# Attention loop: another order of context chunks, and output units 0 and 1 evicted by ScalarE and added by GpSimd

### What is the reference?

```python
def _dequant_matmul(x, qw, scales):          # 4-bit codes, one scale per 128 rows and column
    w = (qw.astype(jnp.float32) - 8.0) * jnp.repeat(scales, 128, axis=0)
    return x @ w

q = rope(dequant_matmul(z, qw_q, scales_q))   # 32 heads of 128, z = layernorm(x)
k = rope(dequant_matmul(z, qw_k, scales_k))   # 8 heads, each shared by 4 query heads
v = dequant_matmul(z, qw_v, scales_v)
scores = where(causal, q @ k.T / sqrt(128), min)
ctx = softmax(scores) @ v                     # all in float32
x = x + dequant_matmul(ctx, qw_o, scales_o)
```

### What was edited?

`SPARED` goes from unit 5 to units 0 and 1, each with a spare buffer. The score tile of place 5 moves to place 4. The chunks of batch 0 stand at places 9, 10, 10, 11 (before: 9, 10, 11, 11), those of batch 1 at 15, 17, 18, 19 (before: 15, 16, 17, 17). The places of the split, of some weight conversions, of the key's swap and of the value's turn become constants with new values.

```diff
-S_PLACE = (0, 1, 2, 3, 5, 6, 7, 8)
-PV_AT = {9: (0, (0,)), 10: (0, (1,)), 11: (0, (2, 3)), 15: (1, (0,)), 16: (1, (1,)), 17: (1, (2, 3))}
-HI_AT = {12: 0, 18: 1}
-LO_AT = {13: 0, 19: 1}
+S_PLACE = (0, 1, 2, 3, 4, 6, 7, 8)
+PV_AT = {9: (0, (0,)), 10: (0, (1, 2)), 11: (0, (3,)), 15: (1, (0,)), 17: (1, (1,)), 18: (1, (2,)), 19: (1, (3,))}
+HI_AT = {12: 0, 19: 1}
+LO_AT = {12: 0, 19: 1}
+C_WO = 11
+C_KV0 = 8
+C_SWQ = 10
+C_WQ = 15
+C_SWK = 15
+C_WKV = 15
+T_V = 17
+C_V = 17
+F_K = 1
...
-SPARED = (5,)
+SPARED = (0, 1)
...
-        spare = sb("spare", [P, TOK])
+        spares = [sb(f"spare{i}", [P, TOK]) for i in range(len(SPARED))]
+        spare = spares[0]
...
-                        if i == 13 and has_q and not (last and j == REP - 2):
+                        if i == C_WQ and has_q and not (last and j == REP - 2):
...
-                            due(act, spare_added, spare_c.at(g, k))
-                            scaled_copy(spare, i % 2, sc_o[:, (g * REP + j) * KT + n:(g * REP + j) * KT + n + 1],
+                            due(act, spare_added, spare_c.at(g, k - len(SPARED) + 1))
+                            scaled_copy(spares[SPARED.index(n)], i % 2, sc_o[:, (g * REP + j) * KT + n:(g * REP + j) * KT + n + 1],
                                         unit_c.at(g, at[j, "O", n][0] + 1))
-                        if i == 15 and not last and j == 1:
+                        if i == C_SWK and not last and j == 1:
...
-                        if i == 16 and not last and j % 2 == 1:
+                        if i == C_WKV and not last and j % 2 == 1:
...
-                        if i == 5 and j == 2 and not last:
+                        if i == F_K and j == 2 and not last:
                             finish_k(g + 2, kT[:, 1 - par, :])
...
-                pool.tensor_tensor(acc[:, n, :], acc[:, n, :], spare[:], ALU.add).then_inc(spare_added, 1)
+                pool.tensor_tensor(acc[:, n, :], acc[:, n, :], spares[SPARED.index(n)][:], ALU.add).then_inc(spare_added, 1)
...
-                        if i == 16 and j == REP - 1 and not last:
+                        if i == T_V and j == REP - 1 and not last:
                             turn_v(kv_acc, g * 2 + 2, tile_c.at(g, REP * len(TILES)),
```

More of the change, by code:

```diff
@@ L463, in emit @@
                                            accum_out=total[:, n:n + 1]).then_inc(exp_done, 1)
-                        if i == 11:
+                        if i == C_WO:
                             due(act, unit_done, unit_c.at(g, at[j - 1, "O", KT - 1][0] + 1 if j else 0))
                             convert(w_o, raw_o, ld_o, (g * REP + (j + 1)) * 16, w_o_ready)
-                        if i == 8 and ("K", 0) in units.values():
+                        if i == C_KV0 and ("K", 0) in units.values():
                             scaled_copy(kv_acc, 0, sc_k[:, (g + 1) * KT:(g + 1) * KT + 1],
                                         unit_c.at(g, at[j, "K", 0][0] + 1))
-                        if i == 8 and ("V", 0) in units.values():
+                        if i == C_KV0 and ("V", 0) in units.values():
                             due(act, kT_ready, g + 2)
@@ L475, in emit @@
                                         unit_c.at(g, at[j, "V", 0][0] + 1))
-                        if i == 10 and has_q:
+                        if i == C_SWQ and has_q:
                             u, v_n, _ = at[j, "Q", KT - 1]
@@ L487, in emit @@
                             act.activation(ctx_hi[:, hp, b * S:(b + 1) * S], pv[:], ACT.Copy).then_inc(hi_done, 1)
-                        if i == 17 and not last and j == REP - 1:
+                        if i == C_V and not last and j == REP - 1:
                             copy_v(v[:, 1 - par, :], g * 2 + 3)
```

### What did one profiled run look like?

How to read it: one execution, slowest core, us unless ns; L and a number is a source line. 1 busy time by engine, 2 the same in 40 slices (tenths; PEclk the granted TensorE clock), 3 DMA queues, 4 the chain that set the end, 5 groups by cost and what they waited for, 6 DMA issues and landing times. The chain is left out here.

```text
span 1790.7 us, 21054 instructions
## 1 busy us (share of the span) xinstructions
PE 1586.8 (89%) x6880; PEld 1046.3 (58%) x6880; DVE 1356.7 (76%) x2078; ACT 914.7 (51%) x1686; POOL 578.1 (32%) x463
## 2 busy tenths in 40 slices
PE   4899999999999999999999988767899767888999
PEld 3466666666666666666666655465455446445444
DVE  7688788788788788788788867586578578678881
ACT  3345455455455455455554453233458776567630
POOL 2246346446446446446446444210110100000000
PEclk9999999999999999999999999979889855898999
DMA  5001101101102102101101000050634200000121
GB/s 183 24 25 59 36 25 59 36 24 59 36 24 59 36 24 59 36 25 59 36 24 48 24 25 23 18 190 37 129 74 69 91 1 1 1 36 1 47 77 41
DMA packets 30963, 84.20 MB, mean 47 GB/s; under 512 B 6006, under 2 KB 7304, under 8 KB 30600
## 3 DMA queue, kind: packets, MB, share of 16 engines
q1 hardware_dynamic: 30856, 82.87, 15.8%
HBM read 70.27 MB, written 12.58 MB: 46 GB/s over the span
## 5 line engine op out<-in xcount | busy, mean ns | idle before, releaser
L518 DVE SCALAR_TENSOR_TENSOR acc<-pj,sc_o,acc 128x1024 f32<-128x1024 f32 x232 | 293.8, 1278 | 89.4 <-PE pj L649 86.1
L628 POOL TENSOR_TENSOR prob<-prob,inv_total 128x512 f32<-128x512 f32 (+3 forms) x256 | 189.6, 745 | 385.4 <-DVE inv_total L560 385.4
L518 DVE SCALAR_TENSOR_TENSOR q_acc<-pj,sc_q,q_acc 128x1024 f32<-128x1024 f32 x224 | 286.2, 1278 | 34.5 <-PE pj L649 29.3
L649 PE MATMUL pj<-ctx_hi,w_o 128*128 128x512 f32 x528 | 237.1, 449 | 25.5 <-ACT spare L407 12.3
L649 PE MATMUL pj<-zT_hi,w_q 128*128 128x512 f32 x512 | 225.6, 441 | 4.0 <-PEq L81 3.1
L649 PE MATMUL pj<-ctx_lo,w_o 128*128 128x512 f32 x528 | 207.9, 394 | 0.0
L461 ACT ACTIVATE prob<-ps,low_max 128x512 f32<-128x512 f32 (+3 forms) x256 | 134.1, 526 | 144.4 <-DVE low_max L553 144.3
L649 PE MATMUL pj<-zT_lo,w_q 128*128 128x512 f32 x512 | 204.5, 399 | 0.0
L703 PE MATMUL ps<-kT,qT 128*128 128x512 f32 (+3 forms) x512 | 185.7, 445 | 10.5 <-ACT prob L461 10.5
L727 PE MATMUL pv<-probT,v 128*128 128x512 f32 (+3 forms) x512 | 169.5, 433 | 0.0
L649 PEld LDWEIGHTS pj<-ctx_hi,w_o 128*128 128x128 f32 x528 | 99.1, 188 | 110.5 <-DVE acc L518 43.0
(11 more groups left out here) (338 smaller groups left out, 3141.0 us busy)
## 6 DMA issues: line engine op xcount, KB each, us to landing
raw_o<-in_w_o SPq DMA_DIRECT2D x33, 512.0 KB, 3.6
raw_q<-in_w_q SPq DMA_DIRECT2D x32, 512.0 KB, 3.6
x_ring<-qk_kept SPq DMA_DIRECT2D x64, 128.0 KB, 5.1
ln_x<-in_x SPq DMA_DIRECT2D x8, 512.0 KB, 6.9
raw_kv<-in_w_k SPq DMA_DIRECT2D x8, 512.0 KB, 3.6
raw_kv<-in_w_v SPq DMA_DIRECT2D x8, 512.0 KB, 4.6
x<-in_x SPq DMA_DIRECT2D x8, 512.0 KB, 6.6
x_kept<-x SPq DMA_DIRECT2D x8, 512.0 KB, 2.9
```

The source lines that it names most:

```text
L518: dve.scalar_tensor_tensor(out=dst, in0=pj[slot][:], scalar=scale, in1=dst, op0=ALU.mult, op1=ALU.add).then_inc(evac_v, 1)
L628: pool.tensor_tensor(prob[:, k % PROBS, 0:w], prob[:, k % PROBS, 0:w], inv_total[:, n:n + 1].to_broadcast([P, w]), ALU.mult).then_inc(norm ...
L649: ins = pe.matmul(pj[slot][:, b * S:(b + 1) * S], lhs, part[:, b * S:(b + 1) * S], start=n == 0, stop=n == 1)
```

### How long did it take before?

| | before |
|---|---|
| time, median of 3 (lowest to highest) | 1805.98 us (1798.77 to 1807.09) |
| span of the profiled execution | 1790.7 us |
| that execution's own time | one of the three above; the page doesn't say which |
| TensorE matmul busy | 1586.8 us (89%) |
| VectorE busy | 1356.7 us (76%) |
| ScalarE busy | 914.7 us (51%) |
| GpSimd busy | 578.1 us (32%) |
| attention loop, 567 to 834 us (267 us): TensorE, VectorE, ScalarE, GpSimd busy | 255.55, 216.19, 136.16, 132.72 us |
| mean eviction of an output unit in the loop: VectorE, ScalarE | 1278 ns, 1115 ns |
| granted TensorE clock in that stretch | 1.00 of full speed |

### What happened to the run time?

Run time went down by 1.2%.

| | before | after |
|---|---|---|
| time, median of 4 | 1804.31 us (1798.77 to 1807.09) | 1777.45 us (1773.02 to 1784.01) |
| ratio, 95% interval | | 0.9881 [0.9859, 0.9903] |
| span of the profiled execution (its time after: 1773.02 us) | 1790.7 us | 1771.0 us |
| TensorE matmul, VectorE, ScalarE, GpSimd busy | 1586.8, 1356.7, 914.7, 578.1 us | 1577.3, 1327.5, 947.1, 653.1 us |
| attention loop, first score matmul to first matmul of its last unit | 1062.64 us | 1034.99 us |

The ratio and its interval are as recorded; the quotient of the two medians in the table is 0.9851.

The account below looks back on a forecast made before the run. TensorE sets the attention loop's pace, and its waits for a projection buffer can be won. 0.5 + 0.16 + 0.3 = about 0.95 us x 32 slots = 30 us, from 1806 to 1776 us, range 1761 to 1802.

Parts of the forecast that it names:

- the largest term: Before output unit 7: its 0.60 us wait for ScalarE's eviction of unit 5 goes, counted as 0.5 us a slot.
- a unit plus a chunk: Before units 3, 5, 6 and 7: a context chunk now stands there, so VectorE's 1278 ns evictions are covered.
- Unit 2, 0.16 us a slot: Output unit 2 no longer waits for unit 0, which goes to ScalarE without VectorE's backlog: 0.16 us a slot.
- unit 1's wait for the key/value eviction: Before output unit 1: this wait stays, as that eviction is not touched; no gain counted.
- Chunk 2, 0.3 us a slot: Batch 0's chunk 2 at place 10 covers part of the 6.7 us wait for turned probabilities: 0.3 us a slot.
- The way to end slower: Last chunk, copy and subtraction at place 19 delay VectorE; first score tiles hold TensorE 0.7 us: about 1828 us; slower: 0.13.
- GpSimd's idle time: GpSimd takes one more add of 2395 ns per slot, beside 104.7 us idle before its present adds.
- Behind the loop: After the attention loop: nothing changes, with the clock at full speed as before.

Follow-up runs that it names:

- the new order alone: Changed kernel with all its new places, but only unit 5 evicted by ScalarE, as before the change (SPARED = (5,)): 1790.1 us, ratio 0.9953.
- the new evictions alone: Changed kernel with all places of the kernel before, so only SPARED = (0, 1) with its two spare buffers is new: 1805.82 us, ratio 1.0045.

### Why the prediction came out near, and which of its steps did not hold

The loop has 32 slots, one for each query head and four (0 to 3) to a group; a slot has 20 places. The prediction counted from 1806 us and gave 1776 us, as 0.95 us saved in each slot. Measured were 1777.45 us, a ratio of 0.9881 [0.9859, 0.9903], and the trace shows the attention loop 27.7 us shorter, 0.86 us a slot; its first seven groups, at a granted clock of 1.00 in both executions, won 0.78 us a slot. The direction and the largest term were right; the other terms were not all the ones that made the total. That 1776 and 1777.45 us lie so close is partly luck. The kernel before took 1797.52 and 1798.21 us (medians) when it was timed again, and the ratio stands for some 21 us (an estimate, 1.2% of 1798) in place of the forecast 30: a start that was too high and a saving that was too large offset each other.

**The main cause.** TensorE sets the pace of the loop, and the time came out of its waits for a projection buffer and for a probability tile. The largest part is the stop before the last output unit, number 7, whose buffer was still being emptied of unit 5 with unit 6 alone between them: 0.54 to 0.60 us in every slot. In the changed kernel two context chunks (matmuls over 128 keys each) stand between them too, and the stop is gone. The prediction had 0.5 us, from unit 5's eviction on ScalarE, and that step held. It holds through the two parts of the change together. With the new order alone the kernel took 0.9953 of the time before, because units 0 and 1 queued up on VectorE and the third output unit then came 0.6 to 0.8 us later after unit 1 than in the changed kernel. With the new evictions alone it took 1.0045: the last unit waited just as long as before, now for VectorE, and the fourth lost 0.33 us behind a weight conversion on ScalarE. The two together took 0.9881. In the first seven groups the order alone gives 5.1 us and the evictions alone cost 4.0 us; together they give 21.7 us.

**The chunks hide the eviction.** The prediction said that VectorE's evictions of 1278 ns fit under a unit plus a chunk. With batch 1's chunks put back before units 4 and 5, the last unit waited again (0.78 us between starts, where matmuls otherwise start every 0.23 us) in three of the four slots of a group, and the first seven groups grew by 7.6 us.

**Unit 2, 0.16 us a slot: half of it.** The prediction said that output unit 2 would no longer wait once unit 0 went to ScalarE. It won 0.18 us in slots 0 and 2 of a group and nothing in slots 1 and 3. With batch 0's chunk 2 put back to place 11 it won 0.2 us in all four slots, so the eviction on ScalarE does what was forecast, and it is the chunk at place 10 that undoes it in two slots. There unit 0 comes 0.2 us later against unit 1 (1.33 us between their last matmuls instead of 1.53), and unit 2 waits for unit 0's eviction: 0.42 us from unit 1's last start to unit 2's first, instead of 0.23. In the same two slots unit 1's wait for the key/value eviction, which the prediction took to stay, no longer shows (11 waits instead of 22), but unit 1 comes no earlier for it than the unit two places ahead. The prediction added up terms that were not independent.

**Chunk 2, 0.3 us a slot: this term was too large.** The prediction had chunk 2 of the first batch cover part of the wait for the turned probabilities, and counted as much as the whole reported wait (6.7 us in 24 slots). With the chunk put back that wait was 12.7 us instead of 8.6 in 24 slots, so the chunk does cover some of it. But the kernel took 0.9881 of the time before, no different from the whole change, and its loop was 3.9 us longer: 0.12 us a slot. The chunk wins 0.40 and 0.62 us in slots 0 and 2, in which ScalarE also evicts the first key or value unit, and loses 0.22 us in slots 1 and 3. That the reported wait rose all the same, from 6.7 to 8.6 us in 24 slots, goes with the score tile of the next paragraph: with that tile put back it was 3.3 us.

**What stood in its place.** The prediction did not speak of the fifth score tile, which the change moves from place 5 to place 4. With the tile alone put back, the first seven groups were 5.7 us longer, 0.20 us a slot, and the kernel took 0.9919 of the time before. At its old place TensorE came to turn that tile before GpSimd had normalised it, and the unit of place 9 came at least 0.33 us later in every slot; slot 0 loses this gain again by waiting longer for the turned probabilities. So a term that was left out made up for most of what two others lacked, some 0.18 us for chunk 2 and 0.07 us for unit 2.

**The way to end slower did not happen; another loss did.** The prediction feared that VectorE, with the last subtraction at the last place, would enter the next slot late and cost TensorE 0.7 us 32 times. In three of four slots the units of the first four places came when they did before, to 0.01 us. In slot 2 of a group the fourth query unit came 0.67 us later. There VectorE finishes the next key, now at place 1, while GpSimd makes its adds, and the operation took 1.94 us instead of 1.20. It is not the number of adds that costs this. With one add (the new order alone) the operation took about 1.39 us and the unit came 0.11 us later; with two adds and batch 1's chunks put back it took about 1.37 us and the unit came 0.09 us later. In both, slot 1 is longer by some 0.55 us, so that the first add begins 1.2 us into slot 2; in the changed kernel it begins 1.7 us into it, and VectorE meets more of it. So GpSimd's idle time, by which the prediction judged its heavier load, did not tell what the adds would cost: that hangs on what VectorE does while they run, and the key's finish at place 1 meets the first of them. At place 9 slot 2 is no worse than before, since the kernel before paid for the same operation from place 5: its unit at place 9 came 0.78 us later in slot 2 than in slots 0, 1 and 3.

**Behind the loop.** The prediction took nothing to change there, and no operation did. The two profiled executions have 646.9 us behind the loop before and 654.8 us after, which is why the spans differ by 19.7 and not by 27.7 us. A part of this is the execution that was profiled before. Its span of 1790.7 us cannot belong to one of the three times given with it: where both are on record a time is 1.7 to 2.1 us above its span, so it took some 1792.5 us (an estimate), less than the lowest time, 1798.77. It is also below all 27 spans of the same kernel in the later runs (1792.1 to 1801.2 us), and its granted clock, 0.948, is above all of theirs (0.941 to 0.946). With the median of those spans, 1796.3 us, some 652 us lie behind the loop before, and with the median of the changed kernel's four, 1775.5 us, some 659 us after (estimates, if the loop is as long in each execution). So some 7 us of what the loop won are lost again behind it. In the four runs of the changed kernel the time follows the granted clock: 1773.02, 1775.23, 1779.67 and 1784.01 us at 0.944, 0.943, 0.940 and 0.938. The leftover is less than that scatter, and no run here isolates it; its cause stays open. Part 2 of both pages has the clock at nine tenths or more in the first 25 of 40 slices, which is the loop but for its end, and lower slices only after them.

The parts do not add up. Measured by putting one back at a time, the evictions are worth 16.6 us of the first seven groups, batch 1's chunks 7.6, the tile 5.7 and chunk 2 of batch 0 4.0: 33.9 us in all for a gain of 21.7. Each was measured with the others in place, and they help each other. The new places of the split, of the two conversions, of the key's finish and of the value's turn were not tried one by one (the key's swap kept its place, 15).

### What carries over to other kernels?

With two buffers in rotation, count for each unit what its engine does between the unit two back and itself: an eviction longer than one unit (1.28 us against 0.93 us here) needs a filler there or another engine, and taking work from the evicting engine without moving the filler gained nothing (1.0045). When a schedule changes in several places, walk through the slot place by place, and compare stretches at the same granted clock; a total that fits the forecast can be made of other terms than those forecast.

### What did the runs show of the hardware that was not expected?

VectorE and GpSimd slowed each other where both read tensors in SBUF, the on-chip memory that holds all operands here but the matmul outputs such as `pj`. The operation that finishes the key reads two such tensors on VectorE; its group before and after (count | busy, mean ns):

```profile
L524 DVE SCALAR_TENSOR_TENSOR kT<-kv_acc,swapped 128x1024 f32<-128x1024 f32 x5 | 6.0, 1203 | 0.0
```

```profile
L534 DVE SCALAR_TENSOR_TENSOR kT<-kv_acc,swapped 128x1024 f32<-128x1024 f32 x5 | 9.7, 1940 | 0.0
```

After the change it meets GpSimd's two adds (timeline, group 3, start of slot 2, at 540.81):

```profile
542.56 5.75 POOL L628 TENSOR_TENSOR acc<-acc,spare 128x1024 f32<-128x1024 f32 x2
...
544.08 1.97 DVE L534 SCALAR_TENSOR_TENSOR kT<-kv_acc,swapped 128x1024 f32<-128x1024 f32 x1
...
545.97 1.27 DVE L528 SCALAR_TENSOR_TENSOR q_acc<-pj,sc_q,q_acc 128x1024 f32<-128x1024 f32 x1
```

The pair of adds takes 5.75 us there and about 4.75 us in slots where nothing meets it; VectorE's operation takes 1.97 us, 0.77 us over its mean of before. The first add, at its usual 2.40 us, would end at about 544.96 (an estimate), 0.9 us after VectorE's operation has started, and the two delays are of about that size: it looks as if VectorE's operation did its work after the first add, and the second add after VectorE's operation. The eviction at 545.97, which reads one operand from `pj` and one from SBUF, took 1.27 us beside the second add; VectorE's evictions of output units ran at 1281 ns against 1278 ns beside twice as many adds. The Trainium skill, "SBUF — State Buffer", section "Who interferes with whom", says that a VectorE instruction with two SBUF inputs contends with a GpSimd instruction that reads SBUF, while one with at most one SBUF input, outside the 2-port modes, does not. The traces agree with both halves, with the numbers above.
